# Paired heads in the state product, and a pairwise add ahead of the row sums

**Profiler page.** The page is one execution under the profiler, slowest core; times in us unless marked ns, Lnnn a source line. Parts: engine busy times, 40 slices in busy tenths (PEclk is TensorE's granted clock), DMA queues, the critical chain, the costliest instruction groups (busy, mean ns, idle before and its releaser), DMA issues.

```text
span 336.3 us, 5055 instructions
## 1 busy us (share of the span) xinstructions
PE 297.8 (89%) x1758; PEld 253.5 (75%) x1758; DVE 247.1 (73%) x603; ACT 150.4 (45%) x283; POOL 152.7 (45%) x181
## 2 busy tenths in 40 slices
PE   1999999999999999994985639699999999999990
PEld 1887668876788767882554429599999999999990
DVE  3278964878567884769688939959897887979730
ACT  1763527346165443473015513345564665556400
POOL 5435240331464216467003482417883846645252
PEclk9999999999999999998699567879999999999997
DMA  7949503000050000401000020536564767653032
GB/s 254 363 164 392 210 1 129 0 0 0 0 189 0 0 0 25 163 25 38 2 0 13 22 68 1 172 104 174 185 181 146 185 179 227 193 182 37 1 40 34
DMA packets 14039, 34.45 MB, mean 102 GB/s; under 512 B 1665, under 2 KB 9665, under 8 KB 11969
## 3 DMA queue, kind: packets, MB, share of 16 engines
q1 hardware_dynamic: 10176, 29.41, 24.5%
q0 software_dynamic: 3712, 4.72, 8.6%
q10 hardware_dynamic: 128, 0.03, 0.1%
HBM read 28.89 MB, written 5.28 MB: 102 GB/s over the span
## 4 chain that ended last, share of the span: by engine, by line
PE 61%; DVE 17%; ACT 5%; POOL 4%; issue 4%; DMA 4%; SPq 2%; ACTq 1%; POOLq 0%; DVEq 0%
PE bank L825 22%; PE bank L1105 14%; PE bank L927 9%; PE bank L988 6%; DVE dense L1249 5%; DMA x<-in_x 3%; PE bank L1082 2%; PE bank L989 2%; PE bank L1125 2%; ACT dense L667 1%; PE bank L1135 1%; DVE hs_lo_all L1533 1%; SPq L324 1%; POOL out L554 1%; POOL keep L418 1%
## 5 line engine op out<-in xcount | busy, mean ns | idle before, releaser
L554 POOL DMA_INDIRECT out<-eo,slot x24 | 36.7, 1528 | 44.2 <-DVE eo L1537 36.4
L779 ACT ACTIVATE hs_all<-bank 128x288 f32<-128x288 f32 x64 | 26.4, 413 | 32.9 <-PE bank L825 32.9
L825 PE MATMUL bank<-xT_hi,w_hi 128*128 128x288 f32 x128 | 39.7, 310 | 1.0 <-DVE xT_lo L1525 1.0
L927 PE MATMUL bank<-keep 128*128 128x256 f32 x128 | 39.8, 428 | 0.0
L825 PE MATMUL bank<-xT_hi,w_lo 128*128 128x288 f32 x128 | 39.0, 304 | 0.0
L825 PE MATMUL bank<-xT_lo,w_hi 128*128 128x288 f32 x128 | 38.6, 302 | 0.0
L544 POOL DMA_INDIRECT xg<-xf_s,slot x24 | 29.0, 1208 | 15.4 <-issue 6.6
L1105 PE MATMUL bank<-hs_hi_all,w_hi 128*128 128x288 f32 x112 | 35.7, 319 | 0.0
L1105 PE MATMUL bank<-hs_lo_all,w_hi 128*128 128x288 f32 x112 | 33.9, 303 | 0.0
L1105 PE MATMUL bank<-hs_hi_all,w_lo 128*128 128x288 f32 x112 | 33.9, 303 | 0.0
L825 PE MATMUL bank<-xhT,dense 128*128 128x256 f32 x144 | 33.9, 395 | 0.0
(11 more groups left out here) (224 smaller groups left out, 664.3 us busy)
## 6 DMA issues: line engine op xcount, KB each, us to landing
wraw<-in_w SPq DMA_DIRECT2D x16, 1024.0 KB, 5.6
dense<-da_s SPq DMA_DIRECT2D x8, 512.0 KB, 4.5
dense<-in_in_projT SPq DMA_DIRECT2D x1, 1160.0 KB, 6.5
keep<-in_up SPq DMA_DIRECT2D x1, 1024.0 KB, 8.6
keep<-in_down SPq DMA_DIRECT2D x1, 1024.0 KB, 11.5
xf_s<-xf SPq DMA_DIRECT2D x4, 256.0 KB, 2.1
out<-shn SPq DMA_DIRECT2D x4, 256.0 KB, 2.2
x<-in_x SPq DMA_DIRECT2D x2, 256.0 KB, 5.8
```

The lines of the kernel that those rows point to most:

```text
L554: gp.indirect_dma_start(out, bass.IndirectOffsetOnAxis(ap=rows_of(t, c), axis=0), eo[0:SUBS[c], t % 2, c, :], None, compute_op=ALU.add)\
L779: act.activation(hs[:, f, 0:n], pH[f % 3][:, 0:n], ACT.Silu).then_inc(s["hs_ready"], 1)
L825: ins = pe.matmul(out_, l, r, start=(n == 0), stop=(n == len(pairs) - 1))
L927: ins = pe.matmul(pW[half][:, 0:D], tok(u, f, half), wdn[:, f, :], start=(f == 0), stop=(f == KU - 1))
```

**Timings so far.**

| what | value |
|---|---|
| time, median of 3 runs | 335.97 us (335.48 to 337.0) |
| profiled execution's own time; its span | 338.09 us; 336.3 us |
| busy share of the span: TensorE, VectorE, ScalarE, GpSimd | 89%, 73%, 45%, 45% |
| TensorE busy in the stretch 90 to 125 us | 35.00 of 35 us, granted clock 1.00 |
| TensorE busy in the stretch 160 to 195 us | 25.24 of 35 us, granted clock 0.83 |
| chain that ended last: TensorE, VectorE | 61%, 17% of the span |
| the two state matmuls' lines in that chain, L988 and L989 | 6% and 2% |
| 28 passes of projections (L825, 128x256) from 91.16 us | 6.21 us |
| row sums L951, four passes: second batch, last batch | 0.50 us, 0.58 us |
| TensorE's idle time ahead of the last batch's first state product, until GpSimd's squares (L418) | 4.74 us |

**Reference program.**

```python
x = L0_attn_x                      # 4 x 256 tokens, 256 channels
xn = _layernorm(x, axis=-1)
x = x + attn(xn, ...) + ffn(xn, ...)

# attn: a Mamba2 layer, then a mixture of 8 experts (top 2), with residuals
def step(h, inp):                  # scan over 256 tokens, 8 heads of 64 channels
    dt_t, x_t, B_t, C_t = inp
    dA = jnp.exp(dt_t * A)
    h = h * dA[:, :, None, None] + dt_t[:, :, None, None] * x_t[..., None] * B_t[:, None, None, :]
    y = jnp.einsum('bhpn,bn->bhp', h, C_t)
    return (h, y)
...
y = ys.transpose(1, 0, 2, 3) + Dp[None, None, :, None] * xh
y = y.reshape(Bsz, L, D_INNER)                 # 512 channels
y = rmsnorm(y * silu(z), ssm_norm_w)           # needs a sum of squares per token
return y @ out_proj_w.T
# ffn: square(relu(x @ up)) @ down, plus (x @ expert_weight) * scale, then a layer norm
```

**Modification.** TensorE takes two heads at a time. It waits until M of both is there, issues the 256-column matmul of the even head and that of the odd head, then both 128-column matmuls, and then the down projections that stood behind each of the two heads. The wait's target is thus the second head's. The small projection of the next batch (project_dt) stays behind heads 0 and 1 and their two down projections. VectorE's reduction over four channel groups becomes one addition of groups 0, 1 to groups 2, 3, with an output of 2x256, and TensorE's row sums accumulate over its two halves.

```diff
-        gsum = sb("gsum", [P, SEQ])
+        gsum = sb("gsum", [P, 2, SEQ])
...
-                    ins = pe.matmul(tB[:, half:half + 1], gsum[:, half * P:(half + 1) * P], ones[:, 0:1],
-                                    start=True, stop=True)
+                    ins = product(tB[:, half:half + 1], [(tok(gsum, c, half), ones[:, 0:1]) for c in range(2)])
...
-                for hd in range(NH):
-                    pe.wait_ge(s["M_ready"], NH * b + hd + 1)
-                    m = L[:, hd % RING, :]
-                    cols = slice(hd * HD, (hd + 1) * HD)
-                    lo, at = (hd % 2) * HD, (hd // 2 % 2) * SEQ
-                    yb = pY[hd // 4]
-                    pe.matmul(yb[lo:lo + HD, at:at + SEQ], xdt[:, 0, cols], m[:, 0:SEQ], start=True, stop=False)
-                    pe.matmul(yb[lo:lo + HD, at + P:at + SEQ], xdt[:, 1, cols], m[:, SEQ:SB], start=False, stop=True)\
-                        .then_inc(s["y_ps"], 1)
-                    more = 1 if last else BETWEEN[hd]
+                for hd in range(0, NH, 2):
+                    pe.wait_ge(s["M_ready"], NH * b + hd + 2)
+                    heads = []
+                    for e in (hd, hd + 1):
+                        lo, at = (e % 2) * HD, (e // 2 % 2) * SEQ
+                        heads.append((pY[e // 4][lo:lo + HD, at:at + SEQ], L[:, e % RING, :],
+                                      slice(e * HD, (e + 1) * HD)))
+                    for yb, m, cols in heads:
+                        pe.matmul(yb, xdt[:, 0, cols], m[:, 0:SEQ], start=True, stop=False)
+                    for yb, m, cols in heads:
+                        pe.matmul(yb[:, P:], xdt[:, 1, cols], m[:, SEQ:SB], start=False, stop=True)\
+                            .then_inc(s["y_ps"], 1)
+                    more = 2 if last else BETWEEN[hd] + BETWEEN[hd + 1]
                     for half, f in downs[n:n + more]:
                         ffn_down(half, f)
                     n += more
-                    if hd == 1 and not last:
+                    if hd == 0 and not last:
                         project_dt(i)
...
-                ve.tensor_reduce(gsum[:], gsq.rearrange("p c t -> p t c"), AX.X, ALU.add).then_inc(s["gsum_ready"], 1)
+                ve.tensor_tensor(gsum[:], gsq[:, 0:2, :], gsq[:, 2:KI, :], ALU.add).then_inc(s["gsum_ready"], 1)
```

**Outcome.** Faster: a run takes 1.1% less time than it did.

The changed kernel takes 332.49 us in the median of 11 runs (330.36 to 335.27), the kernel before 336.38 us in the median of 11 (lowest 335.48; one run of 989 us, far from all others, is left out of the comparison). The ratio is 0.9891, with a 95% interval of 0.9854 to 0.9928: 1.1% faster, about 3.7 us. The profiled execution took 334.28 us (span 332.5 us), that of before 338.09 us (span 336.3 us).

A forecast was written before the change was run, and what follows sets the result against it. TensorE was taken to bound the first three batches, VectorE's queue to lead in the last. 3.6 us from three batches plus 2.4 us from the last make 6.0 us: 335.97 to 330.0 us, range 326.3 to 334.2 us.

The forecast's parts named there:

- An estimated 0.5 us of the pair's 1.58 us: TensorE, each pair of heads: neighbouring passes of even and odd head overlap in part, saving an estimated 0.5 us.
- 0.3 us a pair from fewer switches between state products and down projections: TensorE, each pair: some 0.2 us is lost at a switch; half of the switches go, saving about 0.3 us.
- TensorE would wait 0.7 us for head 1's M: First three batches: TensorE waits 0.7 us before the first pair and about as much before the third, against the gain.
- The row sums' 0.4 us a batch: TensorE, first three batches: the doubled row sums add up to 0.4 us a batch, against the gain.
- Three batches, 3.6 us in all: First three batches: 3.2 us a batch gained, less waits and row sums, leaves 1.2 us each, 3.6 us together.
- The last batch, 2.4 us: Last batch: VectorE's earlier add and the shorter reduction, less 0.3 us for the row sums, give 2.4 us.
- VectorE's add after the last heads was to come 1.5 us earlier: Last batch: earlier state outputs bring VectorE's add forward by about 1.5 us, the later first pair already paid.
- the reduction's 1.2 us: Last batch, path to the routing: VectorE's 1.93 us reduction becomes an addition like the one of 0.69 us, saving 1.2 us.

**Why the prediction was right, and where its steps missed.**

The prediction was 330.0 us with a range of 326.3 to 334.2 us. The kernel took 332.49 us where it had taken 336.38 us: inside the range, and faster as forecast, but by about two thirds of the 6.0 us that the sum promised.

**The main cause.** Two heads whose outputs lie on different halves of the 128 partitions (128x64 weights each) go through TensorE at the same time when their matmuls stand next to each other. A pair holds TensorE 0.80 us, and one head alone had held it 0.79 us. One pass of each head together took 0.39 us, one alone 0.38 us. When the pairs were formed of heads with outputs on the same half (each head's two matmuls one behind the other), a pair took 1.45 us, and the kernel 339.95 us in the median (336.32 to 340.9), no faster than before. The overlap and the fewer changes between state products and down projections together gave TensorE 3.8 us a batch; waits for VectorE took 2.0 us of it and the longer row sums 0.45 us, and a batch got 1.25 us shorter (some 0.1 us of the sum is left over). With pairs alone, the sum of squares left as it was, it took 332.78 us: the pairs are the whole gain. The Trainium skill, "TensorE: Matmul & The Clock Gate", section "Part 3: Packing small matmuls — row/col tiling", says that matmuls on different tiles of the array run concurrently, and that the output's first partition picks the column tile; this case's traces agree, with 0.80 against 1.45 us.

**"An estimated 0.5 us of the pair's 1.58 us" from overlap: right in kind, too small.** The estimate let only neighbouring passes of the two heads overlap in part. They overlapped fully. The pair on two halves took 0.80 us and the pair on one half 1.45 us, so the overlap gave 0.65 us a pair, 2.6 us a batch where 2.0 us was predicted.

**0.3 us a pair from fewer switches between state products and down projections: right.** From the first state product of a batch to the next projections TensorE took 14.25 us before and 10.45 us after, its wait inside left out. Of these 3.8 us, 2.6 us are overlap, and 1.2 us a batch or 0.3 us a pair are left for the switches. The pairs on one half bear it out: a pair with its down projections took 3.37 us in place of 3.71 us. The working behind the term was rougher: 28 passes in 6.21 us give 0.89 us for four and not the 0.86 us that it used.

**TensorE would wait 0.7 us for head 1's M (the matrix that VectorE makes for a head) at the first pair and "about as much" at the third: the first right, the second was 1.34 us.** Before, VectorE waited for TensorE twice a batch, 0.97 us ahead of its addition over the first four heads and 2.86 us after the last head. The prediction read only the second, but the third pair depends on the first. In the changed kernel that wait is gone: VectorE works without a break from the batch's first product to the M of the third pair, and so sets when that pair can start. After the last head it still waits 1.40 us. With VectorE's scans of four heads left out in the first three batches, the 1.34 us wait was gone, and a batch took 37.6 us in place of 39.04 us. The same cut in the kernel before left its 40.29 us as they were. So of 3.8 us that TensorE was given per batch, 2.0 us came back as waits for VectorE, in a stage where TensorE had been busy without a break.

**The row sums' 0.4 us a batch: right.** They took 0.45 us (0.36 to 0.81 us between two other jobs of TensorE). The new sum alone, heads one by one, made a batch 0.45 us longer and the kernel slower, 337.81 us.

**Three batches, 3.6 us in all: 3.2 us measured.** That this is so close is in part luck. The overlap was 0.6 us a batch larger than predicted and the waits 0.6 us longer, which cancels. And the prediction's own terms, 3.2 less 0.7, 0.7 and 0.4, make 1.4 us a batch and not its 1.2 us; measured were 0.67, 1.25 and 1.24 us.

**The last batch, 2.4 us: the term that failed.** It gave 0.2 us (38.90 to 38.72 us from its first product to the slot table). Its two parts missed separately. VectorE's add after the last heads was to come 1.5 us earlier; from the batch's start it came 0.66 us earlier (22.19 to 21.53 us). The first pair started when head 1's M was there, 6.49 us after TensorE's last work where it had been 4.74 us. The granted clock was then 0.50, 0.68 and 0.66 in the three stretches of 5 us from 155 to 170 us (before 0.80, 0.52 and 1.00). It fell to half a second time, for 167 to 170 us, after TensorE had been idle 1.91 us ahead of the third pair. The last pair waited behind two down projections (four passes) that took 2.08 us where they take 1.13 us at full clock. And the reduction's 1.2 us were on the path only until TensorE became it: the addition was ready at 173.44 us, the output product kept TensorE until the sums could start at 174.55 us, and VectorE waited 1.31 us for them. From the start of VectorE's sum to the scale factor it took 2.86 us in place of 3.03 us. The prediction read the reduction's place in VectorE's queue, and not what stands ahead of its reader in TensorE's queue. The new sum alone showed the same wait, 1.15 us. The Trainium skill, "VectorE: DVE Perf Modes", section "Rules for kernel authors", advises to consider restructuring a reduction on the hot path. The addition was indeed shorter here, 0.69 us in place of 1.93 us; little of that reached the time, as its reader was busy.

Up to the row sums the last batch did get 0.60 us shorter (27.52 to 26.92 us). Behind them, in work that the change doesn't touch, it lost 0.42 us again (11.38 to 11.80 us): the granted clock was 0.53 there, from 180 to 185 us, in place of 1.00, and eight small passes took 1.42 us in place of 1.06 us.

**What stays open.** How much the lower clock costs the last batch up to the row sums. With the last batch head by head and the rest paired, TensorE had full clock from 160 to 175 us, yet the batch took 38.76 us and the kernel 333.02 us, the same within the spread of the runs. Up to the row sums it was 0.16 us shorter than with pairs, and behind them 0.2 us longer. With pairs and the old reduction the last batch took 37.83 us, 0.9 us less than in the changed kernel. Of this, 0.4 us lie behind the row sums; the other 0.5 us one trace of each doesn't tell from the clock's timing. The changed kernel's runs lie between 330.36 and 335.27 us at mean granted clocks of 0.951 to 0.933: the runs under 332 us have 0.943 to 0.951, those over 334 us 0.933 to 0.942. The stretches that cause this weren't found.

**What to carry to other kernels.**

Matmuls with 64 weight columns are worth placing side by side where their outputs lie on different halves of the partitions: here the second one was free. Before counting the gain, look at the slack of the engine that feeds them, at the place in its queue where it is needed: what exceeds it comes back as a wait, 2.0 of 3.8 us here. A shorter instruction on the path pays only if its reader's engine is free when it ends, so read the reader's queue too; and leave the change of the sum out where TensorE is the bound, as it cost 0.45 us a batch.

**What the runs showed of the hardware.**

- Two fp32 matmuls with 128x64 weights (each two passes of 256 columns), outputs on partitions 0 to 63 and 64 to 127, overlapped fully, weight loads included: four passes in 0.65 us, as two alone.
- The two heads' passes ran at once: two passes, one of each head, lay in 0.39 us, where one alone takes 0.38 us.
- With both outputs on the same half, the second head's matmul of 256 columns began 0.70 us after the first's (76.39 to 77.09 us), with the first head's matmul of 128 columns between them, and the pair took 1.45 us, only 0.13 us less than two single heads (0.79 us each).
- Fewer changes between 128x64 and 128x128 weights saved TensorE time without any overlap: a pair with its eight passes of down projections took 3.37 us in place of 3.71 us.
- Four more passes with one column each and a fresh 128x128 weight load cost TensorE 0.45 us, 0.11 us a pass. That the weight load sets this, and not the one column, is likely but not separated.
- Taking about 3.7 us a batch from VectorE (four times scans of 0.68 and 0.40 us, less a copy of 0.15 us) moved the kernel before by nothing, and the paired kernel by 1.48 us a batch.
